# An attention and feed-forward layer: the second query tile's scores as three rounded-fp32 products behind the transposes

## The chip, the cores and the metric

The kernel runs on one core of one Trainium2 chip. The metric is the device time of one execution in microseconds (us). TensorE (PE) does the matrix products, VectorE (DVE), ScalarE (ACT) and GpSimd (POOL) the rest, SyncE (SP) starts the transfers. Each engine works through its own list of instructions in order and waits on semaphores for the others.

## The reference

One layer with adaptive normalisation for 16 batches of 256 tokens of width 256. The attention has 16 heads; queries and keys have 128 plain and 64 rotated numbers, and the keys' and values' plain part comes from a latent of 64.

```python
h = _layernorm(x) * (1 + ca) + sa
q = rmsnorm(h @ wq_a.T, q_norm_w) @ wq_b.T            # 16 heads of 128 + 64
kv = h @ wkv_a.T                                      # 64 latent + 64 rotated
...
scores = jnp.einsum('bqhd,bkhd->bhqk', qf, kf) * SCALE
scores = jnp.where(causal[None, None], scores, jnp.finfo(scores.dtype).min)
probs = jax.nn.softmax(scores, axis=-1)
attn = jnp.einsum('bhqk,bkhd->bqhd', probs, v)
x = x + ga * (attn.reshape(B, S, NH * D_V) @ wo.T)
h = _layernorm(x) * (1 + cb) + sb
x = x + gb * _L0_ffn_ref(h, ...)                      # 256 -> 1024 -> 256, gelu, top-k tokens
```

## The kernel before

The program has four stages: weights are prepared, the projections of all batches are made, then comes the attention of all batches, then the feed-forward part. The change lies in the attention.

The attention handles two heads at a time. A batch has 8 such pairs, p = 0 to 7, and there are 16 batches, so 128 pairs; u = 8b + p numbers them. A head's queries are projected onto the keys' latent beforehand, so that a query and a key both have 128 numbers: 64 of the latent and 64 rotated ones. The 256 query tokens are two tiles of 128. By the causal mask the first tile needs 128 keys and the second 256, so the scores of one head fill 384 columns of one bank: columns 0 to 127 for the first tile, 128 to 383 for the second. Head j of a pair uses `bank[1 + j]`, key_t for j = 0 and key_sw (the two halves of key_t swapped) for j = 1.

A product of two plain fp32 operands appears in the trace as two matmul instructions, a product of rounded operands (type F32R, "fp32r") as one. Where more precision is wanted from rounded operands, the kernel adds three products: high by high, high by low and low by high, where low is what the rounding left over. The query projection (`queries`) and the output projection (`project`, through `three`) are made in that way, the scores in plain fp32.

The order is written by hand, one list per engine, as a software pipeline over the pairs. In iteration p the engines do this:

- PE (`attention`, L619 to L635): `scores(p)`; `turn_probs(p-2)`, six transposes of normalised probabilities; `queries(p+2)`, ten products; then, by p mod 4, `weigh` (1: the probabilities of four pairs times the latent) or a piece of `project` (2: twelve products, 3 and 0: six).
- DVE: `masked(p)` adds the mask to the scores, scales them and takes the row minimum, one head after the other; `invert(p-1)` makes the reciprocals of the row sums; `split_o` (p mod 4 = 2, 3) makes the low part o_lo of the attention output for `project`; `keep_pt(p-2)` copies head 0's transposed probabilities out of the bank; `rotate(p+2)` starts the rotary part of a later query. In p = 5 comes `split_q`, the low parts of the next batch's rows, and in p = 4 and 5 `gate`.
- ACT: `latent_rows(p+1)` copies the latent part of a query; `round_o` makes o_hi; `keep_pt(p-2)` for head 1; `exps(p, 0)` and `exps(p, 1)`, the exponentials.
- POOL: `finish_rope(p+1)`, three operations that end the rotary part of a query; `normalise(p-1)`, which multiplies the probabilities by the reciprocals; in p = 6 `add_out`, which adds the gated output of the batch before to x.

So one pair's way is: scores (PE), masked (DVE), exps (ACT), invert (DVE) one iteration later, normalise (POOL), transposes (PE) in the iteration after that. Semaphores named below: a_query (POOL finished a query), a_score (a head's scores are in the bank), a_masked, a_exp, a_inv, a_norm (probabilities normalised), a_olo (o_lo made).

## Time and profile before

| | before |
|---|---|
| time, median of 3 runs (lowest to highest) | 972.91 us (970.94 to 974.54) |
| the profiled execution, its own time | 972.74 us |
| its span, first to last instruction | 970.8 us |
| PE busy / PE weight loads busy | 898.6 us (93%) / 801.9 us (83%) |
| DVE / ACT / POOL busy | 624.9 us (64%) / 626.3 us (65%) / 684.7 us (71%) |
| weights and projections, about | 0 to 140 us of the span |
| attention, about | 140 to 742 us |
| feed-forward part, about | 742 to 971 us |

The duration of a matmul in the trace runs to the end of its pipeline, so matmuls overlap; the pace of PE is read from one start to the next. The table of windows sums the busy time of each engine in a stretch and gives the clock granted to PE there (1.00 is full speed, 0.50 half). The timeline lists instructions by start, and neighbours of one line are merged into one row with a count; in brackets stands the idle time of the engine ahead of the instruction and what ended it.

### The profile page before, as it was taken

To read this page: it belongs to the slowest core of one execution; us is meant where nothing else is said; L and a number is where in the kernel's file an instruction comes from. 1 tells how busy PE (TensorE), PEld (TensorE's weight loads), DVE (VectorE), ACT (ScalarE), POOL (GpSimd) and SP (SyncE) were. 2 spreads that over 40 slices of the span, in tenths; PEclk is the share of its full clock that TensorE was granted. 3 is DMA by queue.
4 is the path that set the end of the run, shared out by engine and by line. 5 is a ranking of instruction groups with operands and counts; after the bars stand their busy time and mean duration, and the time that the engine had idled before them with its cause. 6 is when DMAs were issued, how large, how long until landed. Compare 5 with 4: busy or idle time off the path is not lost.

```text
span 970.8 us, 24242 instructions
## 1 busy us (share of the span) xinstructions
PE 898.6 (93%) x6920; PEld 801.9 (83%) x6920; DVE 624.9 (64%) x2746; ACT 626.3 (65%) x2103; POOL 684.7 (71%) x896
## 2 busy tenths in 40 slices
PE   4887969999999999999999999999996888889996
PEld 1555647899899899999999989989985888889996
DVE  2268645676676666766766766766765666667673
ACT  1326756777777777877877777777764544555552
POOL 2016548888888888888888888888884366666564
PEclk9559989999999999999999999999999899999998
DMA  9900000000000000000000000000003011111111
GB/s 278 240 0 2 0 6 2 1 8 0 5 5 0 5 5 0 5 5 0 5 5 0 5 5 0 5 5 0 5 21 117 12 55 47 39 49 54 54 44 39
DMA packets 23534, 27.61 MB, mean 28 GB/s; under 512 B 2016, under 2 KB 20528, under 8 KB 23248
## 3 DMA queue, kind: packets, MB, share of 16 engines
q1 hardware_dynamic: 22656, 26.68, 9.2%
q10 hardware_dynamic: 816, 0.54, 0.2%
q0 software_dynamic: 32, 0.03, 0.1%
q8 instruction: 13, 0.21, 0.1%
q14 instruction: 17, 0.14, 0.0%
HBM read 22.99 MB, written 4.26 MB: 28 GB/s over the span
## 4 chain that ended last, share of the span: by engine, by line
PE 69%; POOL 12%; issue 8%; DVE 6%; SPq 2%; ACT 1%; DMA 1%; POOLq 0%; DVEq 0%; ACTq 0%
PE bank L568 17%; PE bank L594 9%; PE bank L579 8%; PE bank L414 5%; PE bank L412 5%; PE bank L413 5%; PE bank L547 3%; PE bank L548 3%; PE bank L553 3%; PE bank L554 3%; PE bank L549 3%; POOL h_m L1422 3%; POOL f_rstd L1415 2%; PE bank L498 1%; POOL h L1428 1%
## 5 line engine op out<-in xcount | busy, mean ns | idle before, releaser
L1410 POOL TENSOR_TENSOR probs<-probs,row_inv 128x256 f32<-128x256 f32 (+1 forms) x256 | 209.4, 839 | 43.1 <-DVE row_inv L904 35.5
L1194 ACT ACTIVATE probs<-scored,row_min 128x128 f32<-128x128 f32 (+1 forms) x512 | 226.6, 446 | 2.2 <-DVE row_min L878 1.1
L876 DVE CUSTOM_DVE_ANT_0 scored<-bank,mask_pad 128x128 f32<-128x128 f32 x256 | 73.3, 286 | 119.6 <-issue 108.4
L1204 ACT ACTIVATE pt<-bank 128x384 f32<-128x384 f32 x128 | 63.0, 493 | 120.6 <-PE bank L579 120.6
L568 PE MATMUL bank<-key_t,query 128*128 (+2 forms) x512 | 109.3, 336 | 1.0 <-POOL query L1400 1.0
L1398 POOL TENSOR_TENSOR query<-pe_rot,pe_cos 64x256 f32<-64x256 f32 x128 | 93.0, 727 | 24.2 <-ACT query L1184 18.9
L1395 POOL TENSOR_TENSOR pe_rot<-pe_rot,rope 128x256 f32<-128x256 f32 x128 | 96.1, 751 | 18.2 <-DVE pe_rot L889 14.0
L579 PE MATMUL bank<-ident,probs 128*128 128x128 f32 x768 | 106.0, 275 | 1.6 <-POOL probs L1410 1.1
L878 DVE CUSTOM_DVE_ANT_0 scored<-bank,mask_pad 128x256 f32<-128x256 f32 x256 | 107.5, 420 | 0.0
L579 PEld LDWEIGHTS bank<-ident,probs 128*128 128x128 f32 x768 | 91.0, 141 | 17.1 <-POOL probs L1410 6.1
L568 PE MATMUL bank<-key_sw,query 128*128 (+2 forms) x512 | 105.0, 328 | 0.0
L1400 POOL TENSOR_TENSOR query<-pe_rot,pe_cos 64x256 f32<-64x256 f32 x128 | 93.9, 734 | 10.0
L1194 ACT ACTIVATION_READ_ACCUMULATOR probs<-scored,row_min 128x1 f32 x512 | 97.4, 190 | 0.0
L1283 ACT ACTIVATE act_hi<-bank,b_col 128x256 fp32r<-128x256 f32 x128 | 66.8, 522 | 43.5 <-PE bank L414 43.5
L594 PE MATMUL bank<-pt,lat_now 128*64 128x256 f32 (+1 forms) x1024 | 90.3, 329 | 0.0
L888 DVE TENSOR_TENSOR pe_cos<-bank,rope 128x256 f32<-128x256 f32 x128 | 54.4, 425 | 53.4 <-PE bank L554 49.9
L547 PE MATMUL bank<-q_hi,wq_hi 128*128 128x256 f32 x256 | 83.3, 325 | 4.4 <-ACT q_hi L1166 2.3
L568 PEld LDWEIGHTS bank<-key_sw,query 128*128 128x128 f32 x512 | 77.7, 192 | 6.7
L594 PEld LDWEIGHTS bank<-pt,lat_now 128*64 128x64 f32 x1024 | 64.1, 137 | 22.8 <-issue 0.2
L412 PE MATMUL bank<-wout_hi,o_hi 128*128 128x256 f32 x256 | 72.9, 285 | 6.1 <-DVE o_lo L908 6.1
L568 PEld LDWEIGHTS bank<-key_t,query 128*128 128x128 f32 x512 | 69.2, 193 | 7.4 <-issue 5.3
L414 PE MATMUL bank<-wout_lo,o_hi 128*128 128x256 f32 x256 | 73.4, 287 | 0.0
(169 smaller groups left out, 2756.5 us busy)
## 6 DMA issues: line engine op xcount, KB each, us to landing
x_sb<-in_L_attn_hidden_states SPq DMA_DIRECT2D x4, 1024.0 KB, 12.5
mod_h<-mod_rows SPq DMA_DIRECT2D x16, 256.0 KB, 3.5
out_x<-f_out SPq DMA_DIRECT2D x16, 256.0 KB, 2.2
key_t<-in_L_attn_wo SPq DMA_DIRECT2D x1, 2048.0 KB, 17.6
gate_a<-mod_rows SPq DMA_DIRECT2D x16, 128.0 KB, 2.9
qn_t<-in_L_ffn_w SPq DMA_DIRECT2D x2, 1024.0 KB, 6.8
mod_g<-mod_rows SPq DMA_DIRECT2D x16, 128.0 KB, 2.9
qn_t<-in_L_wmod SPq DMA_DIRECT2D x1, 1536.0 KB, 9.6
```

The costliest lines, as they stand in the source:

```text
L412: mm(out_ap, lh, rh, start=start, stop=False, **kw)
L414: return mm(out_ap, lh, rl, start=False, stop=stop, **kw)
L547: mm(dst[tile], wq_hi0[:, w[tile]], q_hi0[:, :], start=(tile == 0), stop=False, skip_group_check=True)
L568: last = mm(bank[1 + j][:, q0:q0 + n], query[:, p % 2, j * S + q0:j * S + q0 + P], key, start=(q0 == 0), stop=True, skip_group_check=True)
L579: last = nc.tensor.transpose(bank[3 + j][:, n * P:n * P + P], probs[:, p % 2, j, n * P:n * P + P], ident[:, :])
L594: last = mm(bank[5 + i // 2][64 * j:64 * j + 64, (i % 2) * S + S - n:(i % 2) * S + S], lat_now[:, k * KL:k * KL + KL], pt[:, i, j, c0:c0 + ...
L878: v.tensor_tensor_reduce(out=o[:, P:SCORE], in0=s[:, P:SCORE], in1=mask_pad[:, :], scale=-SCALE, scalar=3.0e38, op0=ALU.add, op1=ALU.min, ...
L1194: last = a(probs[:, p % 2, j, c], scored[:, p % 2, j, c], ACT.Exp, scale=-1.0, bias=row_min[:, p % 2, n:n + 1], accum_out=row_sum[:, p % 2 ...
L1395: g.tensor_tensor(pe_rot[:, p % 2, :], pe_rot[:, p % 2, :], rope[:, S:2 * S], ALU.mult).then_inc(pool_step, 1)
L1398: g.tensor_tensor(query[0:64, p % 2, S:2 * S], pe_rot[0:64, p % 2, :], pe_cos[0:64, p % 2, :], ALU.add).then_inc(pool_step, 1)
L1400: g.tensor_tensor(query[64:128, p % 2, 0:S], pe_rot[64:128, p % 2, :], pe_cos[64:128, p % 2, :], ALU.add).then_inc(a_query, 1)
L1410: last = g.tensor_tensor(part, part, inv[:, :, t:t + 1].broadcast_to([P, 2, n]), ALU.mult)
```

## The change

The first tile's scores stay as they are, in plain fp32 and at the head of the iteration. The second tile's scores are taken out of `scores` and become `late_scores`, three rounded products of 256 columns for each head, which PE issues behind `turn_probs` and ahead of `queries`. A head's a_score is now set by the last of these three, for both tiles.

The operands for it are new work. For each pair ACT rounds the second tile of both heads' queries (`round_late(p+1)`, one copy of 128x256, between the two `exps`) and DVE subtracts (`split_late(p+1)`, 128x256, behind `rotate`). For each batch ACT rounds both keys (`round_key`, 128x256, in p = 1 and 6) and DVE subtracts (`split_key`, 128x256, in p = 1 and 6, behind `split_late`). DVE's `keep_pt` moves from behind `split_o` to the head of the iteration, ahead of `masked`. In the last batch `normed2(0)` of the feed-forward part moves from pair 6 to pair 7. POOL's list and SP's list are the same as before.

```diff
@@ PE
             def scores(b, p, first=False):
...
                 if p == 0:
-                    pe.wait_ge(k_swapped, 2 * (b + 1))
+                    pe.wait_ge(k_split, 2 * (b + 1))
                 for j in range(2):
                     if not first:
                         pe.wait_ge(a_masked, 2 * u - 1 + j)
-                    for q0, n in ((0, P), (P, S)):
-                        key = (key_t[:, bass.ds(b * S, n)], key_sw[:, bass.ds((b % 2) * S, n)])[j]
-                        last = mm(bank[1 + j][:, q0:q0 + n], query[:, p % 2, j * S + q0:j * S + q0 + P], key,
-                                  start=(q0 == 0), stop=True, skip_group_check=True)
-                    last.then_inc(a_score, 1)
+                    key = (key_t[:, bass.ds(b * S, P)], key_sw[:, bass.ds((b % 2) * S, P)])[j]
+                    mm(bank[1 + j][:, 0:P], query[:, p % 2, j * S:j * S + P], key, start=True, stop=True, skip_group_check=True)
+
+            def late_scores(b, p):
+
+                pe.wait_ge(a_late, NP * b + p + 1)
+                for j in range(2):
+                    dst, cols = bank[1 + j][:, P:SCORE], bass.ds((b % 2) * 2 * S + j * S, S)
+                    hi, lo = late_hi[:, p % 2, j, :], late_lo[:, p % 2, j, :]
+                    mm(dst, hi, flat(key_hi)[:, cols], start=False, stop=False, skip_group_check=True)
+                    mm(dst, hi, flat(key_lo)[:, cols], start=False, stop=False, skip_group_check=True)
+                    mm(dst, lo, flat(key_hi)[:, cols], start=False, stop=True, skip_group_check=True).then_inc(a_score, 1)
...
                         turn_probs(*before(b, p, 2))
+                    late_scores(b, p)
                     if p + 2 < NP:
                         queries(b, p + 2)
@@ DVE
+            def split_key(b, half):
+
+                dve.wait_ge(k_hi_done, 2 * b + half + 1)
+                src = (key_t[:, bass.ds(b * S, S)], key_sw[:, bass.ds((b % 2) * S, S)])[half]
+                cols = bass.ds((b % 2) * 2 * S + half * S, S)
+                v.tensor_tensor(flat(key_lo)[:, cols], src, flat(key_hi)[:, cols].bitcast(F32), ALU.subtract).then_inc(k_split, 1)
+
+            def split_late(b, p):
+
+                u = NP * b + p
+                dve.wait_ge(a_late_hi, u + 1)
+                src = query[:, p % 2, :].rearrange("p (j n) -> p j n", j=2)[:, :, P:S]
+                v.tensor_tensor(late_lo[:, p % 2, :, :], src, late_hi[:, p % 2, :, :].bitcast(F32), ALU.subtract).then_inc(a_late, 1)
...
                 for p in range(NP):
+                    if not first or p >= 2:
+                        keep_pt(*before(b, p, 2))
                     masked(b, p)
...
-                    if not first or p >= 2:
-                        keep_pt(*before(b, p, 2))
                     if p + 2 < NP:
                         rotate(b, p + 2)
                     elif not last:
                         rotate(b + 1, p + 2 - NP)
+                    if p + 1 < NP:
+                        split_late(b, p + 1)
+                    elif not last:
+                        split_late(b + 1, 0)
+                    if p in (1, 6) and not last:
+                        split_key(b + 1, p // 6)
                     if last and p == NP - 2:
                         variance(0)
+                    if last and p == NP - 1:
                         normed2(0, True)
@@ ACT
+            def round_key(b, half):
...
+            def round_late(b, p):
+
+                u = NP * b + p
+                act.wait_ge(a_query, u + 1)
...
+                a(late_hi[:, p % 2, :, :], query[:, p % 2, :].rearrange("p (j n) -> p j n", j=2)[:, :, P:S], ACT.Copy).then_inc(a_late_hi, 1)
...
                     exps(b, p, 0)
+                    if p + 1 < NP:
+                        round_late(b, p + 1)
+                    elif not last:
+                        round_late(b + 1, 0)
                     if p in (0, 4) and not last:
                         swap_key(b + 1, p // 4)
+                    if p in (1, 6) and not last:
+                        round_key(b + 1, p // 6)
```

On PE, in the loop over the batches, an iteration's head stood like this before (here pair 3; bank1 and bank2 hold the scores, bank3 and bank4 the transposes, bank0 the queries):

```order
L565 ISA [waits a_query]
L568 MATMUL bank1<-key_t,query 128x128 [waits a_masked]
L568 MATMUL bank1<-key_t,query 128x256
L568 MATMUL bank2<-key_sw,query 128x128 [waits a_masked]
L568 MATMUL bank2<-key_sw,query 128x256
L579 MATMUL bank3<-ident,probs 128x128 [waits a_pt_even,a_norm]
L579 MATMUL bank3<-ident,probs 128x128 x2
L579 MATMUL bank4<-ident,probs 128x128 [waits a_pt_odd]
L579 MATMUL bank4<-ident,probs 128x128 x2
L543 REGISTER_ALU
L547 MATMUL bank0<-q_hi0,wq_hi0 128x256 [waits a_latq]
```

and stands like this in the changed kernel:

```order
L582 MATMUL bank1<-key_t,query 128x128 [waits a_masked]
L582 MATMUL bank2<-key_sw,query 128x128 [waits a_masked]
L601 MATMUL bank3<-ident,probs 128x128 [waits a_pt_even,a_norm]
L601 MATMUL bank3<-ident,probs 128x128 x2
L601 MATMUL bank4<-ident,probs 128x128 [waits a_pt_odd]
L601 MATMUL bank4<-ident,probs 128x128 x2
L590 MATMUL bank1<-key_hi,late_hi 128x256 [waits a_late]
L591 MATMUL bank1<-key_lo,late_hi 128x256
L592 MATMUL bank1<-key_hi,late_lo 128x256
L590 MATMUL bank2<-key_hi,late_hi 128x256
L591 MATMUL bank2<-key_lo,late_hi 128x256
L592 MATMUL bank2<-key_hi,late_lo 128x256
```

The two products of 256 columns left the head, and six rounded ones stand behind the transposes, which wait for a_norm; the scores of a pair are complete only there.

On DVE the end of iteration 2 and the beginning of iteration 3 stood like this before (o_lo is `split_o`, pt `keep_pt`, pe_cos and pe_rot `rotate`, scored `masked`):

```order
L904 RECIPROCAL row_inv<-row_sum 128x4 [waits a_norm,a_exp]
L907 ISA
L908 TENSOR_TENSOR o_lo<-bank5,o_hi 128x512 [waits a_ohi]
L896 REGISTER_ALU [waits a_ptr]
L897 COPY pt<-bank3 128x384 [waits a_pv]
L884 REGISTER_ALU
L888 TENSOR_TENSOR pe_cos<-bank0,rope 128x256 [waits a_query,a_qgen]
L889 STREAM_SHUFFLE pe_rot<-bank0 128x256
L873 ISA [waits a_exp]
L718 MEMSET spare 128x1 [waits a_score]
L876 ISA scored,row_min<-bank1,mask_pad 128x128
```

and stand like this in the changed kernel:

```order
L941 RECIPROCAL row_inv<-row_sum 128x4 [waits a_norm,a_exp]
L944 ISA
L945 TENSOR_TENSOR o_lo<-bank5,o_hi 128x512 [waits a_ohi]
L921 REGISTER_ALU
L925 TENSOR_TENSOR pe_cos<-bank0,rope 128x256 [waits a_query,a_qgen]
L926 STREAM_SHUFFLE pe_rot<-bank0 128x256
L902 TENSOR_TENSOR late_lo<-query,late_hi 128x256 [waits a_late_hi]
L934 COPY pt<-bank3 128x384 [waits a_pv,a_ptr]
L910 ISA [waits a_exp]
L741 MEMSET spare 128x1 [waits a_score]
L913 ISA scored,row_min<-bank1,mask_pad 128x128
```

The copy of the probabilities went from behind o_lo to the head of the next iteration, and the subtraction for late_lo stands behind the rotary step; the reciprocals and o_lo still stand behind `masked`.

## Rows read from the trace of the kernel before

**Rows 1.** Windows: stretch, its us, busy time of each engine, PE's clock.

```profile
140.00:710.00 570.00, 564.87 (x4597) 515.51 (x4598) 383.36 (x1951) 429.97 (x1500) 485.95 (x628) 0.99 0.01 4
506.12:524.60 18.48, 18.48 (x154) 16.89 (x152) 11.64 (x62) 13.74 (x48) 16.60 (x23) 1.00 0.00 0
```

**Rows 2.** Timeline of PE, p = 6, 7, 0 and 1: start, us, instruction.

```profile
506.12 0.92 PE L568 MATMUL bank<-key_t,query 128*128 x4
...
507.54 0.82 PE L579 MATMUL bank<-ident,probs 128*128 128x128 f32 x6
508.11 0.36 PE L547 MATMUL bank<-q_hi,wq_hi 128*128 128x256 f32 x1
508.31 0.28 PE L548 MATMUL bank<-q_hi,wq_lo 128*128 128x256 f32 x1
508.43 0.28 PE L549 MATMUL bank<-q_hi,wq_hl 128*128 128x256 f32 x1
...
509.38 0.28 PE L412 MATMUL bank<-wout_hi,o_hi 128*128 128x256 f32 x1
...
510.82 0.82 PE L568 MATMUL bank<-key_t,query 128*128 x4
...
518.57 0.82 PE L568 MATMUL bank<-key_t,query 128*128 x4
```

**Rows 3.** Timeline of PE in the last batch, one head's four score instructions, cut finely.

```profile
714.57 0.38 PE L568 MATMUL bank<-key_sw,query 128*128 128x128 f32 x2
714.57 0.60 PE L568 MATMUL bank<-key_sw,query 128*128 128x128 f32 x3
...
715.22 0.82 PE L579 MATMUL bank<-ident,probs 128*128 128x128 f32 x6
```

**Rows 4.** Timeline of DVE in the same p = 6.

```profile
507.09 0.29 DVE L876 CUSTOM_DVE_ANT_0 scored<-bank,mask_pad 128x128 f32<-128x128 f32 x1 [1.33 <-issue]
...
508.30 0.17 DVE L904 RECIPROCAL row_inv<-row_sum 128x4 f32<-128x4 f32 x1
508.39 0.66 DVE L908 TENSOR_TENSOR o_lo<-bank,o_hi 128x512 fp32r<-128x512 f32 x1
```

**Rows 5.** Timeline of POOL from the same p = 6 on.

```profile
508.62 1.62 POOL L1410 TENSOR_TENSOR probs<-probs,row_inv 128x256 f32<-128x256 f32 x2 [0.56 <-DVE row_inv L904]
510.19 1.28 POOL L1435 TENSOR_TENSOR x_sb<-x_sb,gated 128x512 f32 x1
511.64 0.73 POOL L1395 TENSOR_TENSOR pe_rot<-pe_rot,rope 128x256 f32<-128x256 f32 x1 [0.17 <-POOL x_sb L1435]
...
514.07 1.62 POOL L1410 TENSOR_TENSOR probs<-probs,row_inv 128x256 f32<-128x256 f32 x2
```

**Rows 6.** Timeline of POOL at the attention's end.

```profile
740.11 1.61 POOL L1410 TENSOR_TENSOR probs<-probs,row_inv 128x256 f32<-128x256 f32 x2 [2.31 <-DVE row_inv L904]
```

**Rows 7.** Timeline of PE there: what it waited for, and its pace after.

```profile
730.68 0.39 PE L412 MATMUL bank<-wout_hi,o_hi 128*128 128x256 f32 x1 [0.80 <-DVE o_lo L908]
...
736.74 0.45 PE L412 MATMUL bank<-wout_hi,o_hi 128*128 128x256 f32 x1 [2.40 <-DVE o_lo L908]
...
738.05 1.48 PE L579 MATMUL bank<-ident,probs 128*128 128x128 f32 x6
...
741.78 0.44 PE L579 MATMUL bank<-ident,probs 128*128 128x128 f32 x2 [1.12 <-POOL probs L1410]
```

**Rows 8.** Timeline of DVE and POOL around `split_q`, whose two inputs lie in SBUF.

```profile
540.60 1.80 POOL L1410 TENSOR_TENSOR probs<-probs,row_inv 128x256 f32<-128x256 f32 x2
541.10 0.40 DVE L865 TENSOR_TENSOR q_lo<-qn_t,q_hi 128x256 fp32r<-128x256 f32 x1
541.76 0.92 DVE L865 TENSOR_TENSOR q_lo<-qn_t,q_hi 64x256 fp32r<-64x256 f32 x1 [0.26 <-ACT q_hi L1166]
542.36 0.90 POOL L1395 TENSOR_TENSOR pe_rot<-pe_rot,rope 128x256 f32<-128x256 f32 x1
```

**Rows 9.** Groups of ACT by line in 350 to 600 us: count, busy us, mean ns.

```profile
L1163 ACT ACTIVATE q_hi<-qn_t 128x256 fp32r x7 | 2.9, 412 | 0.0
```

More of the change, by code:

```diff
@@ L90, in adaln_layer @@
         wq_hl1 = sb("wq_hl1", [P, NP * 256], F32R)
+        t_ctx = ExitStack()
+        key_lo = sb("key_lo", [P, 2, 2 * S], F32R, t_ctx)
+        t_ctx.close()
         h2 = sb("h2", [P, 2, NT * D])
+        t_ctx = ExitStack()
+        late_hi = sb("late_hi", [P, 2, 2, P], F32R, t_ctx)
+        late_lo = sb("late_lo", [P, 2, 2, P], F32R, t_ctx)
+        t_ctx.close()
         h2_n = sb("h2_n", [P, NT * D])
@@ L162, in adaln_layer @@
         key_sw = sb("key_sw", [P, 2 * S], F32, a_ctx)
+        key_hi = sb("key_hi", [P, 2, 2 * S], F32R, a_ctx)
         gate_a = sb("gate_a", [P, D], F32, a_ctx)
@@ L255, in adaln_layer @@
         k_swapped = sem("k_swapped")
+        k_hi_done = sem("k_hi_done")
+        k_split = sem("k_split")
+        a_late_hi = sem("a_late_hi")
+        a_late = sem("a_late")
         a_score = sem("a_score")
@@ L311, in last_batches, with flat @@
             return isinstance(b, int) and b + n >= B
+        def flat(a):
+            return a[:, :, :].rearrange("p s n -> p (s n)")
         block = ctx.enter_context(nc.Block())
@@ L986, in _ @@
                 split_q(0, part)
+            for half in range(2):
+                split_key(0, half)
             rotate(0, 0)
             rotate(0, 1)
+            split_late(0, 0)
             attention(0, first=True)
@@ L1174, in swap_key @@
                 a(key_sw[own, bass.ds((b % 2) * S, S)], key_t[other, bass.ds(b * S, S)], ACT.Copy).then_inc(k_swapped, 1)
+            def round_key(b, half):
+                if half:
+                    act.wait_ge(k_swapped, 2 * (b + 1))
+                    src = key_sw[:, bass.ds((b % 2) * S, S)]
+                else:
+                    if not isinstance(b, int) or b >= 2:
+                        act.wait_ge(a_score, 2 * NP * (b - 1))
+                    src = key_t[:, bass.ds(b * S, S)]
+                a(flat(key_hi)[:, bass.ds((b % 2) * 2 * S + half * S, S)], src, ACT.Copy).then_inc(k_hi_done, 1)
+            def round_late(b, p):
+                u = NP * b + p
+                act.wait_ge(a_query, u + 1)
+                if not isinstance(b, int) or u >= 2:
+                    act.wait_ge(a_score, 2 * (u - 1))
+                a(late_hi[:, p % 2, :, :], query[:, p % 2, :].rearrange("p (j n) -> p j n", j=2)[:, :, P:S], ACT.Copy).then_inc(a_late_hi, 1)
             def latent_rows(b, p):
@@ L1253, in _ @@
                 swap_key(0, half)
+            for half in range(2):
+                round_key(0, half)
             latent_rows(0, 0)
+            round_late(0, 0)
             attention(0, first=True)
```

## The prediction, made before the changed kernel ran

> **What bounds the kernel now.** I read the windows first. In a stretch of two heavy and two light iterations, 18.48 us long, PE is busy for all of it at a granted clock of 1.00 (2.4 GHz), while POOL has 16.60, ACT 13.74 and DVE 11.64 us; over the middle of the attention PE has 564.87 of 570 us [rows 1]. So PE's list of instructions is the bound there, and the others keep up because each stays just ahead of it. The timeline of PE gives the iterations from the first score of one to the first score of the next [rows 2]: p = 6 (and 2) takes 510.82 - 506.12 = 4.70 us, p = 7 and p = 0 (and 3 and 4) together 518.57 - 510.82 = 7.75, so 3.88 each, and p = 1 (and 5), with `weigh`, takes 524.60 (the window's end) - 518.57 = 6.03. The question is therefore twofold: what PE saves, and whether the others still come in time when the scores of the second tile move behind the transposes.
>
> **What PE saves.** A head's four score instructions start at 714.57 and end where the transposes start, 715.22 [rows 3]. The third of them, the first of 256 columns, starts at 714.57 + 0.60 - 0.38 = 714.79, so the 256-column part costs 0.43 us and the first tile 0.22. A rounded product of 256 columns has a pace of 508.43 - 508.31 = 0.12 us (0.118 over the ten of `queries`, less the slower first one) [rows 2], and three of them 0.354. PE saves 0.08 us a head, 0.16 a pair, and for 128 pairs **-20.7 us**. The first product behind the transposes takes 508.31 - 508.11 = 0.20; that falls on `late_scores` now instead of `queries`, so it is the same sum.
>
> **A ring that closes in one iteration.** Before, an iteration's scores came ahead of its transposes. Now they are complete behind them, and this makes a ring: late scores of p, `masked(p)`, `invert(p-1)` behind it on DVE, `normalise(p-1)` on POOL, `turn_probs(p-1)` in iteration p+1, and right behind that the late scores of p+1. I follow it from L, the start of the late scores of p.
> - The third product of head 0 starts at 0.20 + 0.12 = L + 0.32 and lasts 0.28 [rows 2]; DVE picks up some 0.05 later, at L + 0.65.
> - From the first `masked` to the reciprocals 508.30 - 507.09 = 1.21 [rows 4]: L + 1.86.
> - From the reciprocals to POOL's start 508.62 - 508.30 = 0.32, and `normalise` itself 1.62 [rows 4, 5]: it ends at L + 3.80.
> - PE follows within 741.78 - 741.72 = 0.06 where it waited for POOL [rows 6, 7]; six transposes take 508.11 - 507.54 = 0.57 [rows 2]. The next late scores can't start before **L + 4.43**.
>
> PE alone would need from L to L, with its 0.16 less: 3.72 for p = 0, 3, 4, 7. There it must now wait 0.71 us at a_norm. For p = 1 and 5 PE needs almost 6 us and nothing changes. The waits can't be repaid by a long iteration, since the ring restarts from each L. I count 61 of the light iterations (four in each of 16 batches, without the first three of the run, which have no transposes or are held by POOL already): 61 x 0.71 = **+43.3 us**.
>
> **The output's low part.** For p = 2 and 6 `split_o` stands behind `masked` too. It starts at L + 1.95 and takes 0.66 [rows 4], so `project` can start at L + 2.65 (1.95 + 0.66 and 0.04 until PE follows). PE arrives there after six late products (0.79) and ten of `queries` (1.19), at L + 1.98. This wait of 0.67 exists in the trace of before only where no `queries` stand ahead: 0.80 us at 730.68, released by o_lo [rows 7]. The iteration becomes 2.65 + 1.44 for twelve products (510.82 - 509.38) + 0.44 for the first tiles + 0.57 = 5.10 instead of 4.43, which covers the ring. 31 times 0.67 is **+20.8 us**. For p = 3 and 7 the same sum with 0.72 for six products is 4.38, inside the ring.
>
> **POOL in p = 6 and 7.** `add_out` stands behind `normalise` there, and from its start to the next `normalise` POOL needs 514.07 - 510.19 = 3.88 us of its own work [rows 5]. Before, PE's slack absorbed it. Now `normalise` ends at L + 3.80, and the next one starts at L + 7.68 at the earliest; the iteration p = 6 takes 5.10, so that is 2.58 in p = 7 where the ring wants 2.18. To this comes the new `split_late`. Its two inputs lie in SBUF like those of `split_q`, which took 0.40 alone and 0.92 when it met POOL's `normalise`; POOL's next operation then took 0.90 and not 0.73, and that `normalise` 1.80 and not 1.62 [rows 5, 8]. In every iteration `split_late` becomes ready while `normalise` runs, waits for its end at L + 3.80 and holds POOL for 0.33: late_lo is there at L + 4.2, before L + 4.43, and only in p = 7 does POOL have no slack for the 0.33. I take 2.58 + 0.33 - 2.18 = 0.73 for 14 batches: **+10 us**. The Trainium skill ("SBUF — State Buffer", section "SBUF: two separate sides") says that VectorE with two SBUF inputs and a GpSimd operation that reads SBUF share one port, which whoever starts first keeps for its whole instruction; by that rule the term is 10 us, without it 0.40 x 14 = 6. The rows of `split_q` agree with it in direction, with 0.52 us lost by DVE and 0.17 by POOL.
>
> **What I cost at nothing.** ACT's `round_late` is 0.41 [rows 9], between the two `exps`; it waits for a_query, which POOL sets at 3.80 + 0.33 + 2.43 (its three operations, 514.07 - 511.64 [rows 5]) - 4.43 = L + 2.13, just before ACT comes to it, and behind it wait `exps(p, 1)` and `latent_rows`, which have until the next iteration's `queries`. ACT had 13.74 us for four pairs [rows 1], 3.43 each; with its new work, 0.41 a pair and two keys a batch, it has 3.95 of 4.43 us, DVE less. If ACT were late by 0.2, POOL would be late by as much, so 61 x 0.2 = 12 us more. `keep_pt` of DVE runs while the late scores do. The start pays about 1.5 us for two key roundings and the first splits, and `normed2` behind the last `masked` gives back about 1: +0.5.
>
> **Sum.** 972.74 (the profiled execution, 0.17 under the median of 972.91) - 20.7 + 43.3 + 20.8 + 10 + 0.5 = 1026.6, so 1026 us.
>
> **Rivals.**
> - *Not slower: PE stays the bound.* The others keep ahead and only the saving is left: 972.74 - 20.7 + 0.5 = 952.5 us. For it speaks that DVE, ACT and POOL have idle time in the windows [rows 1]. Against it stands that the ring is a chain in series; it decides from where the ring is shorter than 3.72 us, 0.71 less than its rows add up to. Chance 0.04.
> - *The waits just eat the saving.* With a ring of some 4.0 us, o_lo in time, the time is 972.74 - 20.7 + 61 x 0.3 + 0.5, about 971. Chance 0.05.
> - *Only the ring.* o_lo and POOL are hidden after all: 972.74 - 20.7 + 43.3 + 0.5 = 996 us. Chance 0.2.
> - *The products save nothing.* If three rounded products with their weights take the 0.43 of before, the light iterations wait for the ring just the same and the others lose 0.16 each, 67 x 0.16 = 11 us: 1037. Chance 0.08.
> - *PE's clock falls.* After an idle time of 2.40 us, ended at 736.74, PE ran at the lower of its two clocks (1.2 GHz): six transposes took 1.48 and not 0.82 [rows 2, 7]. The wait of 0.80 us ended with a product of 0.39, that of 2.40 with one of 0.45 [rows 7]. The longest wait that I expect is 0.71 + 0.73 = 1.4 us, in p = 7. If that is enough, some 3.5 us at half pace follow, 1.8 us a batch: +25, 1051 us. The Trainium skill ("TensorE: Matmul & The Clock Gate", section "Why this matters for your kernels") warns of idle gaps between bursts of matmuls for this reason. Chance 0.1.
>
> **How the numbers follow.** My forecast, with errors of about 0.15 us in the ring (61 x 0.15 = 9) and the ACT lateness (12), reaches from 1012 to 1040 and has a chance of 0.53. For 8 in 10 the range must reach down to the ring alone and up to part of the clock case: 994 to 1047. About 0.5% is what a measurement of this kernel can tell from no change. Faster by over 0.5%: 0.04; within: 0.05; slower: 0.91.
>
> **What would show it.** In the changed profile PE should be idle ahead of the first transpose, released by POOL's probabilities, about 0.7 us in p = 0, 3, 4 and more in p = 7, and ahead of the first product of `project` in p = 2 and 6, released by o_lo; iterations of about 4.43 where 3.88 stood, 5.1 where 4.70 stood, about 5.9 with `weigh`; three rounded products in 0.36 us. If PE is busy without a gap, the ring is wrong; if the gaps end with late_lo, the split is what I took too lightly; if `normalise` takes 1.8 throughout, the shared reads are.

## The result, and the profile after

The changed kernel takes 1032.54 us (median; 1031.19 to 1034.38) beside 971.92 (970.04 to 974.54) for the kernel before on the same chip: a ratio of 1.0623, 95% interval 1.0591 to 1.0655. It is slower by 6.2%. The forecast was 1026 us with a range of 994 to 1047, so the time lies inside it, 6.5 us above the number.

The page of the changed kernel: the engines' busy times, the chain that ended last by engine, and five groups of instructions (count, busy us, mean ns, idle us ahead and what ended most of it).

```profile
PE 906.6 (88%) x7176; PEld 809.6 (79%) x7176; DVE 758.6 (74%) x2906; ACT 688.2 (67%) x2263; POOL 703.3 (68%) x896
...
PE 39%; POOL 22%; issue 20%; DVE 13%; SPq 2%; ACT 1%; POOLq 1%; DMA 1%; DVEq 1%; ACTq 0%
...
L1485 POOL TENSOR_TENSOR probs<-probs,row_inv 128x256 f32<-128x256 f32 (+1 forms) x256 | 209.9, 841 | 81.0 <-DVE row_inv L941 77.5
L601 PE MATMUL bank<-ident,probs 128*128 128x128 f32 x768 | 108.7, 278 | 26.0 <-POOL probs L1485 25.9
L902 DVE TENSOR_TENSOR late_lo<-query,late_hi 128x256 fp32r<-128x256 f32 x128 | 120.1, 939 | 0.2 <-ACT late_hi L1240 0.2
...
L427 PE MATMUL bank<-wout_hi,o_hi 128*128 128x256 f32 x256 | 78.8, 308 | 32.6 <-DVE o_lo L945 32.6
...
L590 PE MATMUL bank<-key_hi,late_hi 128*128 (+1 forms) x256 | 82.6, 322 | 0.9 <-DVE late_lo L902 0.9
```

PE held 69% of the chain before (POOL 12%, DVE 6%) and has 39% now; POOL and DVE stand where it stood. PE's idle time has two main names: the transposes wait 25.9 us for the normalised probabilities, the first product of `project` 32.6 us for o_lo. The new products themselves wait for nothing (0.9 us in the whole run), so the new split is in time.

The windows of the changed kernel (stretch, its us, busy us of PE, weight loads, DVE, ACT, POOL, then PE's clock): the middle of the attention, and one batch.

```profile
200.00:760.00 560.00, 518.47 (x4422) 475.33 (x4422) 465.79 (x1914) 442.04 (x1493) 457.33 (x569) 1.00 0.01 3
505.56:546.03 40.47, 37.48 (x324) 34.33 (x322) 33.63 (x139) 32.01 (x108) 33.00 (x41) 1.00 0.01 3
```

Where PE was busy all the time [rows 1], it now lacks 3 us of a batch of 40.47, and its clock is still 1.00. The same batch in PE's timeline: the first late product of each iteration (L590), and what PE waited for in between.

```profile
505.56 0.36 PE L590 MATMUL bank<-key_hi,late_hi 128*128 x1
...
508.15 0.38 PE L427 MATMUL bank<-wout_hi,o_hi 128*128 128x256 f32 x1 [0.45 <-DVE o_lo L945]
...
510.13 0.87 PE L601 MATMUL bank<-ident,probs 128*128 128x128 f32 x6 [0.49 <-POOL probs L1485]
510.76 0.37 PE L590 MATMUL bank<-key_hi,late_hi 128*128 x1
...
514.45 0.87 PE L601 MATMUL bank<-ident,probs 128*128 128x128 f32 x6 [0.37 <-POOL probs L1485]
515.08 0.36 PE L590 MATMUL bank<-key_hi,late_hi 128*128 x1
...
521.03 0.36 PE L590 MATMUL bank<-key_hi,late_hi 128*128 x1
...
523.61 0.38 PE L427 MATMUL bank<-wout_hi,o_hi 128*128 128x256 f32 x1 [0.42 <-DVE o_lo L945]
...
526.16 0.36 PE L590 MATMUL bank<-key_hi,late_hi 128*128 x1
...
528.73 0.38 PE L427 MATMUL bank<-wout_hi,o_hi 128*128 128x256 f32 x1 [0.42 <-DVE o_lo L945]
...
530.57 0.36 PE L590 MATMUL bank<-key_hi,late_hi 128*128 x1
```

From one L590 to the next: p = 7 takes 5.20 us, p = 0 takes 4.32, p = 1 with `weigh` 5.95, p = 2 takes 5.13, p = 3 takes 4.41. The forecast said 5.16, 4.43, about 5.9, 5.1 and 4.43. In p = 3 PE waits once, and for o_lo and not for POOL. The waits in brackets look smaller than the 0.71 and 0.67 of the forecast because the modelled end of a matmul, which the idle time is counted from, lies behind the start of the next one in an unbroken row; starts are the safer measure.

The ring can be followed in DVE and POOL of p = 0, which starts on PE at 510.76 (DVE first, then POOL).

```profile
511.41 0.29 DVE L913 CUSTOM_DVE_ANT_0 scored<-bank,mask_pad 128x128 f32<-128x128 f32 x1
...
512.53 0.17 DVE L941 RECIPROCAL row_inv<-row_sum 128x4 f32<-128x4 f32 x1
...
513.74 0.94 DVE L902 TENSOR_TENSOR late_lo<-query,late_hi 128x256 fp32r<-128x256 f32 x1
```

```profile
512.78 1.62 POOL L1485 TENSOR_TENSOR probs<-probs,row_inv 128x256 f32<-128x256 f32 x2 [0.47 <-DVE row_inv L941]
514.36 0.92 POOL L1470 TENSOR_TENSOR pe_rot<-pe_rot,rope 128x256 f32<-128x256 f32 x1
```

Masking starts at L + 0.65, the reciprocals at L + 1.77, `normalise` runs from L + 2.02 to L + 3.64, the transposes start at L + 3.69 and the next late products at L + 4.32.

**Where the 59.9 us of span lie** (970.8 to 1030.7). From the `weigh` of p = 5 in the first batch to that in the last, 15 batches on, the trace of before has 170.95 to 724.90, that of after 173.17 to 780.45: +53.3, or 3.56 a batch. The start has lost 2.2 before that, the attention's last stretch 3.4 after it, the feed-forward part 0.9. In that last stretch the last `weigh` lasts 5.05 us and not 2.82:

```profile
797.86 1.54 PE L601 MATMUL bank<-ident,probs 128*128 128x128 f32 x6 [1.84 <-POOL probs L1485]
...
799.34 5.05 PE L616 MATMUL bank<-pt,lat_now 128*64 128x256 f32 x32
```

The windows of these last transposes and of this `weigh`, in the kernel before and then in the changed one, say why: the granted clock is 0.54 and not 1.00.

```profile
741.78:745.41 3.63, 3.63 (x38) 2.63 (x38) 0.56 (x1) 0.49 (x1) 2.73 (x4) 1.00 0.02 5
797.86:804.39 6.53, 6.53 (x38) 4.52 (x38) 0.56 (x1) 0.49 (x1) 2.73 (x4) 0.54 0.11 40
```

Ahead of it PE had waited three times, 1.76 and 1.75 us for o_lo (until 787.03 and 792.29) and 1.84 for POOL (797.86).

### The profile page after: what moved, and what is told of

It reads as the page before. It is cut to its first block, busy times and chain, and to the rows that moved or that the text cites. A ratio compares the mean times of both kernels' runs of the same rounds, so it can differ in the third digit from the quotient of the medians.

```text
span 1030.7 us, 25368 instructions
## 1 busy us (share of the span) xinstructions
PE 906.6 (88%) x7176; PEld 809.6 (79%) x7176; DVE 758.6 (74%) x2906; ACT 688.2 (67%) x2263; POOL 703.3 (68%) x896
## 4 chain that ended last, share of the span: by engine, by line
PE 39%; POOL 22%; issue 20%; DVE 13%; SPq 2%; ACT 1%; POOLq 1%; DMA 1%; DVEq 1%; ACTq 0%
PE bank L616 9%; POOL probs L1485 7%; PE bank L601 5%; PE bank L427 4%; PE bank L582 3%; DVE scored L915 3%; PE bank L429 3%; PE bank L428 3%; POOL h_m L1497 3%; POOL query L1473 2%; POOL x_sb L1510 2%; DVE o_lo L945 2%; POOL f_rstd L1490 2%; POOL query L1475 1%; POOL h L1503 1%
## 5 line engine op out<-in xcount | busy, mean ns | idle before, releaser
L934 DVE COPY pt<-bank 128x384 f32<-128x384 f32 x128 | 71.2, 556 | 84.6 <-PE bank L601 84.3
L601 PE MATMUL bank<-ident,probs 128*128 128x128 f32 x768 | 108.7, 278 | 26.0 <-POOL probs L1485 25.9
L902 DVE TENSOR_TENSOR late_lo<-query,late_hi 128x256 fp32r<-128x256 f32 x128 | 120.1, 939 | 0.2 <-ACT late_hi L1240 0.2
L1470 POOL TENSOR_TENSOR pe_rot<-pe_rot,rope 128x256 f32<-128x256 f32 x128 | 111.3, 870 | 12.8 <-DVE pe_rot L926 10.5
L601 PEld LDWEIGHTS bank<-ident,probs 128*128 128x128 f32 x768 | 86.0, 142 | 35.6 <-POOL probs L1485 26.8
L427 PE MATMUL bank<-wout_hi,o_hi 128*128 128x256 f32 x256 | 78.8, 308 | 32.6 <-DVE o_lo L945 32.6
L427 PEld LDWEIGHTS bank<-wout_hi,o_hi 128*128 128x128 f32 x256 | 48.5, 190 | 45.6 <-DVE o_lo L945 45.6
L590 PE MATMUL bank<-key_hi,late_hi 128*128 (+1 forms) x256 | 82.6, 322 | 0.9 <-DVE late_lo L902 0.9
L562 PE MATMUL bank<-q_hi,wq_hi 128*128 128x256 f32 x256 | 73.3, 286 | 4.6 <-ACT q_hi L1213 2.3
L427 PE MATMUL bank<-h_hi,wq_hi 128*128 128x256 f32 x256 | 72.2, 282 | 1.6 <-DVE h_lo L1067 1.6
L427 PE MATMUL bank<-wq_hl,act_hi 128*128 128x256 f32 x256 | 73.3, 286 | 0.0
```

The source lines that it names most:

```text
L427: mm(out_ap, lh, rh, start=start, stop=False, **kw)
L562: mm(dst[tile], wq_hi0[:, w[tile]], q_hi0[:, :], start=(tile == 0), stop=False, skip_group_check=True)
L590: mm(dst, hi, flat(key_hi)[:, cols], start=False, stop=False, skip_group_check=True)
L601: last = nc.tensor.transpose(bank[3 + j][:, n * P:n * P + P], probs[:, p % 2, j, n * P:n * P + P], ident[:, :])
L902: v.tensor_tensor(late_lo[:, p % 2, :, :], src, late_hi[:, p % 2, :, :].bitcast(F32), ALU.subtract).then_inc(a_late, 1)
L1470: g.tensor_tensor(pe_rot[:, p % 2, :], pe_rot[:, p % 2, :], rope[:, S:2 * S], ALU.mult).then_inc(pool_step, 1)
```

## Experiments

The theory is that the position of the late scores closes a ring through DVE and POOL, and that o_lo behind `masked` adds a second wait. The rivals are that the splits on DVE and ACT cost the time, that shared SBUF reads do, or that the products are no faster than what they replace. Each kernel below is the changed one with the edit shown; `before` ran beside them at 972.2 to 973.3 us.

**1. Reciprocals ahead of the masked scores.** The ring's link from `masked(p)` to `invert(p-1)` is only an order on DVE.

```diff
                 for p in range(NP):
+                    if not first or p >= 1:
+                        invert(*before(b, p, 1))
                     if not first or p >= 2:
                         keep_pt(*before(b, p, 2))
                     masked(b, p)
-                    if not first or p >= 1:
-                        invert(*before(b, p, 1))
```

> DVE makes the reciprocals (invert of p-1) at the head of the iteration, ahead of keep_pt and masked; all else as in the changed kernel. Theory (a ring: late scores, masked, invert, normalise, transposes, late scores): it opens, PE's waits for POOL's probabilities go, 4.41 to 3.72 us in p = 0 and 4, 5.2 to about 4.4 in p = 7; p = 3 and 7 keep about 4.4, because there o_lo still stands behind masked, and p = 2 and 6 keep 5.1. Some 2 us a batch, so about 1000 us (990 to 1010). Rival (DVE has simply too much work with the splits, the order does not matter): no change, 1030 us.

Measured: 1009.21 us, 1.0359 [1.0329 to 1.039]. In the table of waits over 200 to 760 us this row is the only one left for PE (us, count, longest):

```profile
PE bank L427 <- DVE o_lo L945: 21.9, 58, 0.5
```

The waits for the probabilities are gone from the table, 23 us with them. From the first scores of a light iteration without `split_o` to those of the next 3.73 us pass (401.46 to 405.19), with no wait in between: PE's own need of 3.72 was right. From late products to late products, as the 4.32 was counted, it is 3.88 (402.48 to 406.36), so waits of some 0.1 us are left that the table does not list. The ring was real. What stays is the wait for o_lo, 58 times, which is four in a batch (p = 2, 3, 6 and 7), and 36 us over the kernel before.

**2. The low part of the output ahead as well.**

```diff
+                    if not first or p >= 1:
+                        invert(*before(b, p, 1))
+                    if p % 4 in (2, 3) and (not first or p >= 6):
+                        split_o(*group(b, p, 4 + p % 4), p % 4 - 2)
                     if not first or p >= 2:
                         keep_pt(*before(b, p, 2))
                     masked(b, p)
...
```

> As the one with the reciprocals first, and split_o ahead of keep_pt and masked too. Theory: both waits of PE (for the probabilities, for o_lo) are gone and what is left is PE's list with 0.16 us less a pair, or POOL, which needs about 4.1 us of its own for a pair and more where the new subtraction holds its reads: between 955 and 980 us. If the time stays at 1000 or more, DVE or POOL is full and the order was only half of it.

Measured: 1022.17 us, 1.0512 [1.0487 to 1.0537]: a miss, and 13 us worse than the first. DVE's timeline shows why:

```profile
521.38 0.69 DVE L945 TENSOR_TENSOR o_lo<-bank,o_hi 128x512 fp32r<-128x512 f32 x1 [1.10 <-ACT o_hi L1282]
521.99 0.55 DVE L934 COPY pt<-bank 128x384 f32<-128x384 f32 x1
522.47 0.28 DVE L913 CUSTOM_DVE_ANT_0 scored<-bank,mask_pad 128x128 f32<-128x128 f32 x1
```

`split_o` now stands where its input is not there yet, and `keep_pt` and `masked` queue behind it. ACT makes o_hi behind its exponentials of the iteration before, and these need masked scores: by the order of the lists this is another way round, through ACT.

**3. The position alone**, with plain fp32 products and no rounding or splits.

```diff
-                pe.wait_ge(a_late, NP * b + p + 1)
...
-                    mm(dst, hi, flat(key_hi)[:, cols], start=False, stop=False, skip_group_check=True)
-                    mm(dst, hi, flat(key_lo)[:, cols], start=False, stop=False, skip_group_check=True)
-                    mm(dst, lo, flat(key_hi)[:, cols], start=False, stop=True, skip_group_check=True).then_inc(a_score, 1)
+                    mm(bank[1 + j][:, P:SCORE], query[:, p % 2, j * S + P:j * S + S], key, start=False, stop=True, skip_group_check=True).then_inc(a_score, 1)
...
-                        split_late(b, p + 1)
...
-                        round_late(b, p + 1)
```

> The position alone: the second tile's scores stand behind the transposes as in the changed kernel, but as plain fp32 products of query and key, without rounding and without the splits on ACT and DVE. Theory (the position closes the ring): the time stays where the changed kernel is, the ring 4.5 us, p = 1 and 5 longer by 0.16, p = 7 shorter by some 0.4 as no subtraction meets POOL: 1030 to 1042 us. Rival (the new work on ACT, DVE and POOL's reads is what costs): 972 to 985 us.

Measured: 1034.74 us, 1.0634 [1.0612 to 1.0656], with the same wait on PE:

```profile
414.03 0.88 PE L597 MATMUL bank<-ident,probs 128*128 128x128 f32 x6 [0.37 <-POOL probs L1463]
```

The position costs all of it on balance. Two smaller differences inside nearly cancel, both as expected: p = 1 and 5 last 6.11 us here and 5.95 in the changed kernel, which is the products' saving where PE does not wait; p = 7 lasts 4.78 here and 5.20 there, which is what the splits cost (means over the middle batches).

**4. The products alone**, ahead of the transposes as before, and `keep_pt` back in its place.

```diff
                     scores(b, p, first and p == 0)
+                    late_scores(b, p)
                     if not first or p >= 2:
                         turn_probs(*before(b, p, 2))
-                    late_scores(b, p)
```

> The products alone: three rounded products with all their splits, but ahead of the transposes, and keep_pt where it stood before. Theory: the ring through the transposes is open again; what is left is that late_lo comes late, since split_late stands behind rotate and waits for the end of normalise: about 4.18 us from late scores to late scores and 4.4 in p = 3 and 7, against 3.72 of PE. So 985 to 995 us. Rival (the splits are hidden, the position was all): 953 us, the saving of PE alone. Rival (the splits are the cost): 1020 or more.

Measured: 995.90 us, 1.0239 [1.0217 to 1.026], just above the range. Without the ring, three products make the kernel slower by 23 us. Now it is the split that PE waits for, by the starts in p = 0, 1, 4 and 5:

```profile
437.80 0.38 PE L590 MATMUL bank<-key_hi,late_hi 128*128 x1 [0.48 <-DVE late_lo L902]
```

Four times in one table:

| | ahead of the transposes | behind them |
|---|---|---|
| plain products | 972 (before) | 1034.7 |
| three rounded products | 995.9 | 1032.5 |

**5. The old order, split out of PSUM.** In the loop `split_late` subtracts from the columns of the queries' bank in PSUM that `rotate` reads, and not from the query in SBUF; late_lo is then not the low part of this query, the work is as much. It also stands between the two steps of `rotate`, so two things change at once. Otherwise as in 4.

```diff
                     scores(b, p, first and p == 0)
+                    late_scores(b, p)
...
-                src = query[:, p % 2, :].rearrange("p (j n) -> p j n", j=2)[:, :, P:S]
+                src = query[:, p % 2, :].rearrange("p (j n) -> p j n", j=2)[:, :, P:S] if full is None else full.rearrange("p (j n) -> p j n", j=2)
...
+                if late:
+                    split_late(*late, src)
```

> The products in the old order, with split_late in the loop reading the queries' bank in PSUM and not the query in SBUF (wrong low parts, the same work), between the two steps of rotate. Theory (in the old order late_lo is late partly because its subtraction waits for normalise's reads): 5 to 15 us off 996, so 980 to 991 us. Rival (only the order matters): 994 to 998.

Measured: 977.99 us, 1.0067 [1.0043 to 1.009], 18 us less than 4. How much of this is the operand and how much the place was not told apart. In the table of windows PE is busy all the time again, and still the kernel is a little slower than before:

```profile
200.00:700.00 500.00, 499.94 (x4310) 464.44 (x4309) 399.54 (x1858) 426.05 (x1458) 428.72 (x552) 1.00 0.01 4
```

The table hides waits here, since the modelled end of a product lies behind the start of the next. The starts show them, with POOL, ACT and DVE beside PE:

```profile
434.48 0.36 PE L590 MATMUL bank<-key_hi,late_hi 128*128 x1
...
438.82 0.39 PE L582 MATMUL bank<-key_sw,query 128*128 x2
438.96 0.36 PE L590 MATMUL bank<-key_hi,late_hi 128*128 x1
...
446.62 0.39 PE L582 MATMUL bank<-key_sw,query 128*128 x2
446.95 0.38 PE L590 MATMUL bank<-key_hi,late_hi 128*128 x1
```

```profile
445.21 0.73 POOL L1476 TENSOR_TENSOR query<-pe_rot,pe_cos 64x256 f32<-64x256 f32 x1
446.03 0.41 ACT L1241 ACTIVATE late_hi<-query 128x256 fp32r<-128x256 f32 x1
446.47 0.42 DVE L902 TENSOR_TENSOR late_lo<-bank,late_hi 128x256 fp32r<-128x256 f32 x1
```

In p = 6 PE does not wait: 4.48 us from late products to late products (434.48 to 438.96), beside 4.60 before between the first products of `queries` (508.11 [rows 2] to 512.71). So 0.12 is saved in this place too. In p = 1 the late products start 0.33 behind the second head's plain scores and not 0.14: they wait for late_lo, which follows late_hi, which follows the query that POOL ends at 445.94. POOL has worked almost without a break since 439.58 there; from one `normalise` to the next it takes 4.10 us (442.02 to 446.12), more than the light iteration of PE. Over the middle batches p = 2 and 6 are 0.11 to 0.12 us shorter than before, and p = 7, 0 and 4 are 0.20 to 0.29 longer. The products save where PE is the bound, and short waits, here behind POOL, take more than that back; the others were not followed one by one.

**6. The changed order, split out of PSUM.** The same edit of `split_late` in the changed kernel.

```diff
-            def split_late(b, p):
+            def split_late(b, p, full=None):
...
-                        rotate(b, p + 2)
+                        rotate(b, p + 2, late)
```

> In the loop split_late subtracts from the queries' bank in PSUM and not from the query in SBUF, between the two steps of rotate, so that only one of its inputs lies in SBUF (the low parts are wrong numbers, the work is the same). Theory (the meeting of split_late with normalise is hidden in the ring except in p = 7, where it adds 0.33 us): split_late falls from 0.94 to about 0.42 us and the time by 3 to 10 us, 1022 to 1030. Rival (the shared reads set the ring): 1000 us or less.

Measured: 1029.54 us, 1.0582 [1.0551 to 1.0614]. The split falls to less than half of its 939 ns, and the time by 3 us, which is no more than the two intervals leave open. In this order PE does not wait for the split:

```profile
L902 DVE TENSOR_TENSOR late_lo<-bank,late_hi 128x256 fp32r<-128x256 f32 x126 | 53.1, 421 | 5.6 <-ACT late_hi L1241 3.2
```

The traces show where the 3 us lie. All iterations but p = 7 are as long as in the changed kernel, to 0.02 us (means over the middle batches); p = 7 takes 4.97 us and not 5.20. Its `normalise` and its split, first in the changed kernel, then `normalise` and PE here:

```profile
508.15 1.84 POOL L1485 TENSOR_TENSOR probs<-probs,row_inv 128x256 f32<-128x256 f32 x2
508.70 0.40 DVE L902 TENSOR_TENSOR late_lo<-query,late_hi 128x256 fp32r<-128x256 f32 x1
```

```profile
505.37 0.36 PE L590 MATMUL bank<-key_hi,late_hi 128*128 x1
...
507.97 1.61 POOL L1486 TENSOR_TENSOR probs<-probs,row_inv 128x256 f32<-128x256 f32 x2
...
510.34 0.36 PE L590 MATMUL bank<-key_hi,late_hi 128*128 x1
```

In the changed kernel the split of p = 7 takes only 0.40, but it runs inside `normalise` and makes that longer by 0.23, once in a batch.

**7. `keep_pt` back** behind `split_o`.

```diff
-                    if not first or p >= 2:
-                        keep_pt(*before(b, p, 2))
                     masked(b, p)
...
                         split_o(*group(b, p, 4 + p % 4), p % 4 - 2)
+                    if not first or p >= 2:
+                        keep_pt(*before(b, p, 2))
```

> keep_pt back behind split_o, where it stood before; all else as in the changed kernel. Theory: keep_pt at the head runs in the time in which the late scores are made, so it is off the ring, and its old place only makes rotate and split_late later by 0.6 us, late_lo at about L + 4.4 and so just on the ring: 1030 to 1042 us. Rival (the copy ahead of masked holds masked back): 1010 to 1020 us.

Measured: 1028.60 us, 1.0581 [1.0559 to 1.0602]. Neither number: the move cost some 4 us, which is about as much as the two intervals leave open, and the ring stays with it or without. Again only p = 7 differs, 4.97 us and not 5.20 (504.86 to 509.83). Behind `keep_pt` the split comes too late to run inside `normalise`:

```profile
507.46 1.61 POOL L1485 TENSOR_TENSOR probs<-probs,row_inv 128x256 f32<-128x256 f32 x2
508.43 0.92 DVE L902 TENSOR_TENSOR late_lo<-query,late_hi 128x256 fp32r<-128x256 f32 x1
```

So `keep_pt` itself is free at the head; what costs is that the split behind it starts earlier, and in p = 7 it then holds POOL up while PE waits for POOL.

**8. No low part of the output.** `project` takes o_hi in its place, `split_o` is dropped.

```diff
-                pe.wait_ge(a_olo, 2 * n2 + half + 1)
+                pe.wait_ge(a_ohi, 2 * n2 + half + 1)
...
-                        split_o(*group(b, p, 4 + p % 4), p % 4 - 2)
```

> The changed kernel without split_o: project takes o_hi in place of o_lo and waits for a_ohi alone (the low part of the attention output is left out, the products are as many). Theory: the wait of 0.67 us in p = 2 and 6 goes, 31 times, the ring of 4.4 stays: 1032.5 - 20.8 = 1012 us (1008 to 1018). Rival (PE is held by the ring there too): 1025 to 1032.

Measured: 1024.29 us, 1.0533 [1.0509 to 1.0557], 8 us less than the changed kernel and not some 20: a miss. From late products to late products p = 6 is shorter, 4.46 us (497.32 to 501.78) and not 5.13, and p = 7 is longer. PE's timeline at the end of p = 7 and in p = 0:

```profile
505.31 0.48 PE L582 MATMUL bank<-key_t,query 128*128 x2 [0.65 <-POOL query L1471]
...
506.97 1.40 PE L601 MATMUL bank<-ident,probs 128*128 128x128 f32 x6 [0.96 <-POOL probs L1481]
...
511.87 0.39 PE L582 MATMUL bank<-key_t,query 128*128 x2
```

The windows from the first scores of p = 0 to those of p = 1, in the batch before and in this one:

```profile
465.58:470.58 5.00, 4.04 (x33) 3.85 (x33) 2.77 (x16) 3.49 (x14) 4.38 (x7) 1.00 0.00 0
505.31:511.87 6.56, 5.60 (x33) 5.42 (x34) 2.85 (x16) 4.20 (x16) 5.02 (x7) 0.74 0.00 0
```

POOL comes out of p = 6 late by `add_out`. While PE waited for o_lo in p = 6, that lateness was hidden; without that wait it stands open behind p = 7, twice, and p = 7 takes 5.81 us in the first of these batches (462.06 to 467.87) and not 5.20. In the second the clock adds to it: the mean of the stretch is 0.74, a part of it ran at the lower of the two levels, 1.2 and not 2.4 GHz, and it takes 6.56 us and not 5.00. The two waits of 0.65 and 0.96 us stand in 13 batches; in 7 of them the clock fell, in 6 it stayed at 1.00. From `weigh` to `weigh` a fall costs about 0.95 us (21.49 beside 20.54).

**9. Both waits away**: the edits of 1 and 8 together, with the splits.

```diff
+                    if not first or p >= 1:
+                        invert(*before(b, p, 1))
...
-                        split_o(*group(b, p, 4 + p % 4), p % 4 - 2)
```

> The reciprocals first on DVE and no low part of the output (o_hi in its place), so that neither wait of PE is left. Theory: the time comes down to PE's list, 952 us, if POOL and DVE keep up, and to 975 if POOL with its 4.1 to 4.4 us a pair does not. Rival (something else on DVE or ACT holds PE): above 985 us.

Measured: 988.44 us, 1.0158 [1.0141 to 1.0175]: the rival's number. PE still waits for POOL, three times in a batch, and POOL in its turn for ACT's part of the query (31.4 us in 67 waits over 200 to 700 us):

```profile
511.10 0.87 PE L601 MATMUL bank<-ident,probs 128*128 128x128 f32 x6 [0.51 <-POOL probs L1481]
```

**10. Both waits away, and the position alone**: the edits of 1, 3 and 8.

```diff
+                    if not first or p >= 1:
+                        invert(*before(b, p, 1))
...
-                        split_o(*group(b, p, 4 + p % 4), p % 4 - 2)
...
-                        split_late(b, p + 1)
...
-                        round_late(b, p + 1)
```

> Plain fp32 products behind the transposes and no splits, with the reciprocals first on DVE and no low part of the output (o_hi in its place). Theory (the position costs through two waits and nothing else): both are gone, and PE's list is as long as before, so the time is that of before, 968 to 980 us. Rival (the position costs in another way too): above 990 us.

Measured: 979.69 us, 1.0078 [1.0058 to 1.0098]. Of the 62 us that the position costs in 3, 55 are gone with the two waits and `split_o`'s work: the position costs through these, for the most part. Beside 9 it shows the other half: with the waits gone, the three products and their splits make the kernel 9 us slower and not 21 faster.

**11. The old order with an earlier split**: 4, with the reciprocals ahead and `split_late` ahead of `rotate`.

```diff
+                    if p + 1 < NP:
+                        split_late(b, p + 1)
+                    elif not last:
+                        split_late(b + 1, 0)
                     if p + 2 < NP:
                         rotate(b, p + 2)
```

> Three rounded products ahead of the transposes and keep_pt in its old place (the products in the old order), with the reciprocals ahead of masked and split_late ahead of rotate. Theory (in the old order what is left is that late_lo comes late): late_lo comes some 0.8 us earlier and the time falls from 996 to between 960 and 985 us. Rival (the chain of ACT and POOL that makes the query is full): 990 to 1000 us.

Measured: 999.88 us, 1.0293 [1.0258 to 1.0329]: a miss, a few us worse than 4. As in 2, the earlier place is too early. The table of waits over 200 to 700 us (us, count, longest):

```profile
DVE late_lo L902 <- ACT late_hi L1240: 78.2, 103, 1.4
POOL pe_rot L1470 <- DVE pe_rot L926: 33.3, 26, 1.5
```

DVE waits for ACT's rounding, and `rotate` and POOL wait behind it. Two moves were made at once here, and which of them costs was not told apart. No version here beats the kernel before; whether one with all splits in place could is open.

## Why the prediction was right, and where it was wrong

- **PE bounds the kernel before.** Right: as soon as both waits and the splits are gone, the time comes back to within 0.8% of before (10). POOL is closer behind than the windows say: it takes 4.10 us for a light iteration (5).
- **PE saves 0.16 us a pair.** Right for the place the change gives the products: the light iteration without waits takes 3.73 us (1) where 3.72 was forecast, and p = 1 and 5 take 5.95 and not the 6.11 of plain products (3). In the old place it is 0.12 where PE does not wait (5). In the changed kernel the saving is worth little, since PE waits in six of the eight iterations anyway: 3 and the changed kernel differ by 2 us.
- **The ring, +43.3.** Right in mechanism and nearly in size: L + 4.32 and 4.37 measured (p = 0 and 4, the second from 530.57 to 534.94), L + 4.43 forecast, and each link within 0.2 us. In p = 3 the forecast had o_lo's 4.38 inside the ring's 4.43; measured, o_lo ends last, with 4.41. So opening the ring at one link gives 23 us back (1) and not 43: in p = 3 and 7 the wait for o_lo stays.
- **The output's low part, +20.8.** The time of the iteration was right (5.13 beside 5.10). Removing `split_o` alone gives 8 us and not 20.8 (8), and the prediction's own working has the reason: POOL's next `normalise` starts 7.68 after L of p = 6 however short p = 6 becomes. With 4.46 for p = 6 that is 3.22 in p = 7, and by the same sum as before an iteration of 5.80; 5.81 was measured. The expectation of 8 left this out, and the falls of the clock took more.
- **POOL and the shared reads, +10.** The iteration p = 7 was right, 5.20 beside 5.16, by partly other steps. The prediction read the first `split_q` of rows 8 as alone; it ran between the two operations of `normalise`, and that is what made `normalise` 1.80. The split of p = 7 does the same: it takes 0.40 and makes `normalise` 1.84, and `add_out` took 1.46 and not 1.28 beside the splits of p = 6. Where the split waits for the end of `normalise`, as in p = 0, it took 0.94 and POOL's next operation 0.92 and not 0.73. The Trainium skill ("SBUF — State Buffer", section "SBUF: two separate sides") has VectorE with two SBUF inputs and a GpSimd operation that reads SBUF share one port, held for a whole instruction; these rows agree. In this order the second SBUF input is worth 0.23 us a batch, some 3 us (6).
- **`keep_pt` at nothing.** Its place cost some 4 us as the medians stand, 0.23 us a batch by the traces, all of it in p = 7, through the split behind it (7).
- **Start and end at +0.5.** This is the term that was mis-sized. Per full batch the terms give 4 x 0.71 + 2 x 0.67 + 0.73 - 8 x 0.16 = 3.63, and 3.56 was measured, 1 us less over 15 batches. Outside these the forecast had 53.9 - 54.5 = -0.6, the trace has 2.2 + 3.4 + 0.9 = 6.5, so 7 us more. The 2.2 of the start: the forecast took the first light iterations as held by POOL already, but in the first batch the ring takes 4.52 us where POOL's pace was 4.00 (from the transposes of p = 2 to those of p = 5 13.56 and not 12.01), which is 1.5; the other 0.7 are the late products that now stand between these transposes and `weigh`. Of the 3.4 at the end 2.2 are the last `weigh` at the lower clock. The 0.9 of the feed-forward part were not taken apart.
- **The clock.** In the loop it stayed at 1.00 with waits of 0.4 to 0.5 us, as forecast. At the attention's end, where it had fallen before too [rows 7], the last `weigh` now lay at the lower clock, which the forecast did not look at. In 8, with two waits of 0.65 and 0.96 us, it fell in 7 of 13 batches, six transposes in 1.40 instead of 0.87. So that rival was nearer than its chance of 0.1 says. The Trainium skill ("TensorE: Matmul & The Clock Gate", section "Why this matters for your kernels") warns of idle gaps between bursts; these rows agree in direction, and the 6 batches with the same gaps and no fall show that such gaps alone do not decide it.

## What to carry to other kernels

Before moving work behind a step of a software pipeline, follow the work's result through every engine back to that step: if the way round is longer than the iteration, it sets the time, whatever the bound engine saves. Two waits on the same engine hide one another, so their prices may be added for a forecast of both together, but not for the gain of removing one. And look at the engine that comes next in short iterations, not over a longer stretch: POOL has 16.60 us of work in 18.48 [rows 1] and still takes longer for a light iteration than PE.

## What the runs showed of the hardware that was not expected

- One operand of a DVE subtraction of 128x256 read from PSUM and not from SBUF took it from 0.94 to 0.42 us on average beside a busy POOL (the changed kernel and 6), with 3 us of 1032 to gain; in the old order from 0.57 to 0.42, together with an earlier place worth 18 us of 996 (4 and 5).
- A subtraction with two SBUF inputs that ran inside two POOL operations took no longer itself (0.40 us) and made POOL's 1.84 and not 1.61 (508.15 and 508.70 in the changed kernel, 507.97 in 6).
- Three rounded products in the place of the plain ones saved PE 0.12 us a pair where they stood between plain instructions (4.48 beside 4.60, 5), and 0.15 in the place behind the transposes (3.73 beside 3.88, 1). The first rounded product behind plain ones seems slow, 0.20 us to the next start and not 0.12, but the row ahead is shorter by as much: six transposes take 0.57 us up to it [rows 2], and at their own pace of 0.11 it would be 0.65.
- Two waits of 0.65 and 0.96 us in a row brought the clock down in 7 of 13 batches and left it at 1.00 in 6 (8).
